# Attention products as whole probabilities times one block plus two masked corrections, with joined statistics and contiguous moving runs

### Which function is being tuned?

```
def _L0_attn_ref(x, w_lin):                    # H=16, K=31, P=30, R=16
    w = jnp.einsum('btc,fc->btf', x, w_lin).reshape(B, T, H, K)
    w = jax.nn.softmax(w, axis=-1).transpose(0, 2, 1, 3)
    kidx = s_idx - t_idx + P
    we = jnp.where((kidx >= 0) & (kidx < K), take_along_axis(w, clip(kidx, 0, K - 1), -1), 0)
    out = jnp.einsum('bhts,bhsr->bhtr', we, x.reshape(B, T, H, R).transpose(0, 2, 1, 3))
    return out.transpose(0, 2, 1, 3).reshape(B, T, C)

x = x + _layernorm(_L0_attn_ref(_layernorm(x), w_lin))
x = x + _layernorm(_L0_ffn_ref(_layernorm(x), ...))
```

### What does the change do?

The first product takes the whole, unmasked `probs` times the block before (`xbd[e]`, 5 groups of 16 columns, the last with the ones). VectorE makes one masked copy `am[..., 0]` (the places that belong to the query's own block), times the next block; ScalarE makes its negated copy `am[..., 1]`, times the block before, which takes the wrong part out again. So a block and group has three products (80, 64 and 64 columns) for two (68 columns). The ring's unused place is now set to -1e30 ahead of the exponential by two GpSimd memsets per taps step (`pads`). `xbd` keeps the 16 channels of a head next to each other. The aggregating instructions are replaced by two VectorE instructions on joined statistics (`joined`), and the scales on GpSimd take six instructions for four. The host no longer permutes the channels of x.

```diff
-        xbd = sb("xbd", [P, 2, CB + 1, MW, NG])
-        am = sb("am", [P, 2, NG, CB, 2, J])
-        mask = sb("mask", [P, 2, J])
+        xbd = sb("xbd", [P, 2, CB + 1, HS + 1, NG, HC])
+        am = sb("am", [P, 2, CB * NG, 2, J])
+        mask = sb("mask", [P, J])
...
-                    sp.dma_start(xbd[32 * k:32 * k + 32, q, :, HC * k:HC * k + HC, :].rearrange("p b r g -> p b (r g)"),
+                    sp.dma_start(xbd[32 * k:32 * k + 32, q, :, k].rearrange("p b g r -> p b (g r)"),
...
+            def pads(n):
+                q = n % 2
+                po.wait_ge(s["sub_ok"], n * 2 + 6)
+                for u in range(2):
+                    pad = (n % NPR * 2 + u + 1) % J
+                    nc.gpsimd.memset(ew[:, q, u].rearrange("p g k r -> p (g k) r")[:, :, pad:pad + 1], -1e30).then_inc(s["pad_ok"], 1)
+
+            def scales(n, q, total_, apart_, by, rstd_, shift_, k, lo, hi):
+                part = slice(lo, hi)
+                nc.gpsimd.tensor_tensor(apart_[:, q, part], apart_[:, q, part], apart_[:, q, part], ALU.mult).then_inc(s[f"var{k}_ok"], 1)
+                nc.gpsimd.tensor_scalar(by[:, q, part], total_[:, q, part, 1], -1.0 / 64, 4 * EPS, ALU.mult, ALU.add).then_inc(s[f"var{k}_ok"], 1)
+                po.wait_ge(s[f"var{k}_ok"], n * 3 + 2)
+                nc.gpsimd.tensor_tensor(by[:, q, part], by[:, q, part], apart_[:, q, part], ALU.add).then_inc(s[f"var{k}_ok"], 1)
+                po.wait_ge(s[f"var{k}_ok"], n * 3 + 3)
+                nc.gpsimd.tensor_tensor(by[:, q, part], by[:, q, part], neg_half[:, 0:hi - lo], ALU.pow).then_inc(s[f"dev{k}_ok"], 1)
                 po.wait_ge(s[f"dev{k}_ok"], n + 1)
-                nc.gpsimd.tensor_tensor(shift_[:, q, lo:hi], shift_[:, q, lo:hi], rstd_[:, q, lo:hi], ALU.mult).then_inc(s[f"norm{k}_ok"], 1)
+                nc.gpsimd.tensor_tensor(rstd_[:, q, part], by[:, q, part], by[:, q, part], ALU.add).then_inc(s[f"norm{k}_ok"], 1)
+                nc.gpsimd.tensor_tensor(shift_[:, q, part], total_[:, q, part, 0], by[:, q, part], ALU.mult).then_inc(s[f"norm{k}_ok"], 1)
...
+                at(h, i - 1, pads)
...
-                for u in range(2):
-                    wait_apart(ve, s["ve_passed"], s["st_ok"], n * 2 + u + 1)
-                    nc.vector.bn_aggr(mv[:, q, u], st[:, q, u]).then_inc(s["mv_ok"], 1)
+                ve.wait_ge(s["st_ok"], n * 2 + 2)
+                joined(st, total, apart, q, slice(0, 2), "sum_ok")
+
+            def joined(st_, total_, apart_, q, part, ok):
+                nc.vector.scalar_tensor_tensor(total_[:, q, part], st_[:, q, part, 1:3], -1.0, st_[:, q, part, 4:6],
+                                               ALU.mult, ALU.subtract).then_inc(s[ok], 1)
+                nc.vector.tensor_tensor(apart_[:, q, part], st_[:, q, part, 1], st_[:, q, part, 4], ALU.subtract).then_inc(s[ok], 1)
+
+            def joined23(h, i):
+                if i < NCH:
+                    ve.wait_ge(s["st2_ok"], (h * NCH + i) * 2 + 2)
+                if i >= 2:
+                    ve.wait_ge(s["st3_ok"], (h * NCH + i - 2) * 2 + 2)
+                joined(st2, total2, apart2, i % 2, slice(0 if i < NCH else 2, 4 if i >= 2 else 2), "sum2_ok")
...
-                for g in range(NG):
+                H = CB // 2 * NG
+                for t in range(2):
                     nc.vector.tensor_tensor(
-                        am[:, q, g],
-                        probs[:, bass.ds(i * CB, CB), g, None, :].to_broadcast([P, CB, 2, J]),
-                        mask[:, None].to_broadcast([P, CB, 2, J]), ALU.mult).then_inc(s["am_ok"], 1)
+                        am[:, q, t * H:(t + 1) * H, 0],
+                        probs[:, bass.ds(i * CB + t * (CB // 2), CB // 2)].rearrange("p b g j -> p (b g) j"),
+                        mask[:, None].to_broadcast([P, H, J]), ALU.mult).then_inc(s["am_ok"], 1)
...
+                den = pso_pair[q][:, :, 0:NG * MW].rearrange("p t (g w) -> p t g w", g=NG)[:, :, :, SLOT_C:SLOT_C + HS]
+                ve.wait_ge(s["pso_full"], n + 3)
+                nc.vector.reciprocal(rs[:].rearrange("p t (k g) -> p t g k", g=NG), den).then_inc(s["rs_ok"], 1)
+                ve.wait_ge(s["rs_ok"], n + 1)
+                for t in range(2):
...
-                for t in range(2):
-                    m = n * 2 + t
-                    wait_apart(ve, s["ve_passed"], s["st2_ok"], m + 1)
-                    nc.vector.bn_aggr(mv2[:, q, t], st2[:, q, t]).then_inc(s["mv2_ok"], 1)
...
-                for t in range(2):
-                    wait_apart(ve, s["ve_passed"], s["st3_ok"], n * 2 + t + 1)
-                    nc.vector.bn_aggr(mv2[:, n % 2, 2 + t], st3[:, n % 2, t]).then_inc(s["mv3_ok"], 1)
+                    nc.vector.bn_stats(st2[:, n % 2, 2 + t], x2[:, n % 2, t]).then_inc(s["st3_ok"], 1)
...
+                if 0 <= i - 1 < NCH + 2:
+                    joined23(h, i - 1)
...
+            def negative(n):
+                H = CB // 2 * NG
+                for t in range(2):
+                    act.wait_ge(s["am_ok"], n * 2 + t + 1)
+                    half = am[:, n % 2, t * H:(t + 1) * H]
+                    nc.scalar.activation(half[:, :, 1], half[:, :, 0], ACT.Copy, scale=-1.0).then_inc(s["nam_ok"], 1)
...
+                at(h, i + 1, negative)
...
-                for g in range(NG):
-                    pe.wait_ge(s["am_ok"], n * NG + g + 1)
-                    for side in range(2):
+                if n % NCH == 0 and t == 0:
+                    pe.wait_ge(s["probs_ok"], (n // NCH + 1) * J)
+                for term in range(3):
+                    if term == 1:
+                        pe.wait_ge(s["am_ok"], n * 2 + t + 1)
+                    if term == 2:
+                        pe.wait_ge(s["nam_ok"], n * 2 + t + 1)
+                    width = HS + 1 if term == 0 else HS
+                    for g in range(NG):
                         for b in range(CB // 2):
                             e = t * (CB // 2) + b
-                            ins = nc.tensor.matmul(pso[q][t][J * b:J * b + J, g * MW:(g + 1) * MW],
-                                                   am[:, q, g, e, side], xbd[:, q, e + side, :, g],
-                                                   start=(g == 0 and side == 0), stop=(g == NG - 1 and side == 1),
+                            a = probs[:, n % NCH * CB + e, g] if term == 0 else am[:, q, e * NG + g, term - 1]
+                            ins = nc.tensor.matmul(pso[q][t][J * b:J * b + J, g * MW:g * MW + width * HC],
+                                                   a, xbd[:, q, e + (term == 1), 0:width, g, :],
+                                                   start=(g == 0 and term == 0), stop=(g == NG - 1 and term == 2),
                                                    skip_group_check=True)
...
-    ring = ring.reshape(HEADS, 2 * J, HS, NG, HC).swapaxes(3, 4).reshape(HEADS, 2 * J, C)
```

More of the change, by code:

```diff
@@ L28 @@
 SLOT_C = C // HS
-MW = SLOT_C + HS
+MW = SLOT_C + HC
 CB = 8
@@ L48, in wait_apart, with build_program @@
     eng.sem_inc(passed, 1)
-def build_program(nc, x, xp, wd, gw, wsh, wdn, we, out):
+def build_program(nc, x, wd, gw, wsh, wdn, we, out):
     first_d = nc.dram_tensor("first_stores", [8, P, 4], F32).ap()
@@ L83, in build_program @@
         sh = Shared(nc, sems, split, turned, ynt_d, shgate, pb)
-        attention(nc, x, xp, wd, gw, wsh, wdn, split, raw, rows, sems, turned, sh, xn_d, yn_d, ynt_d, x2_d, ident, ones, neg_half, eps, logits, top, banks, pb)
+        attention(nc, x, wd, gw, wsh, wdn, split, raw, rows, sems, turned, sh, xn_d, yn_d, ynt_d, x2_d, ident, ones, neg_half, eps, logits, top, banks, pb)
         work = Area(ctx, nc, "work", 3 * 8192)
@@ L164, in skewed, with attention @@
         step(i, i % 2)
-def attention(nc, x, xp, wd, gw, wsh, wdn, split, raw, rows, sems, turned, sh, xn_d, yn_d, ynt_d, x2_d, ident, ones, neg_half, eps, logits, top, banks, pb):
-    x_blk = xp.rearrange("(h u) (b j) c -> h (u b) j c", h=HALVES, j=J)
+def attention(nc, x, wd, gw, wsh, wdn, split, raw, rows, sems, turned, sh, xn_d, yn_d, ynt_d, x2_d, ident, ones, neg_half, eps, logits, top, banks, pb):
+    x_blk = x.rearrange("(h u) (b j) c -> h (u b) j c", h=HALVES, j=J)
     x_nat = x.rearrange("a (n p) c -> (a n) p c", p=P)
@@ L185, in attention @@
         st = sb("st", [P, 2, 2, 6])
-        mv = sb("mv", [P, 2, 2, 2])
+        total = sb("total", [P, 2, 2, 2])
+        apart = sb("apart", [P, 2, 2])
+        spread_by = sb("spread_by", [P, 2, 2])
         rstd = sb("rstd", [P, 2, 2])
@@ L197, in attention @@
         av = sb("av", [P, 2, 2, C])
-        st2 = sb("st2", [P, 2, 2, 6])
-        mv2 = sb("mv2", [P, 2, 4, 2])
+        st2 = sb("st2", [P, 2, 4, 6])
+        total2 = sb("total2", [P, 2, 4, 2])
+        apart2 = sb("apart2", [P, 2, 4])
+        spread_by2 = sb("spread_by2", [P, 2, 4])
         rstd2 = sb("rstd2", [P, 2, 4])
@@ L202, in attention @@
         x2 = sb("x2", [P, 2, 2, C])
-        st3 = sb("st3", [P, 2, 2, 6])
         yn = sb("yn", [P, 2, 2, C])
```

(61 more changed lines are left out.)

### Where does the old version spend its time?

The page is one execution under the profiler, slowest core; times in us unless marked ns, Lnnn a source line. Parts: engine busy times, 40 slices in busy tenths (PEclk is TensorE's granted clock), DMA queues, the critical chain, the costliest instruction groups (busy, mean ns, idle before and its releaser), DMA issues.

```text
span 1026.9 us, 26709 instructions
## 1 busy us (share of the span) xinstructions
PE 948.8 (92%) x9256; PEld 836.0 (81%) x9256; DVE 841.0 (82%) x2182; ACT 525.1 (51%) x1213; POOL 563.0 (55%) x811
## 2 busy tenths in 40 slices
PE   4997899799789978899999999999999999999995
PEld 3786788687678866678888889999999888888884
DVE  4997998788799866888888578888888688888888
ACT  4893345678334444434333555555555355445552
POOL 3451555622055440047887466666564388786774
PEclk9998999899899969999999999999999999999998
DMA  5633578733268851022231375565667546755654
GB/s 156 183 114 72 168 218 257 238 114 114 67 172 217 250 183 65 22 81 88 88 90 60 95 176 173 180 176 178 178 178 160 189 132 223 224 179 184 188 176 154
DMA packets 155809, 158.16 MB, mean 154 GB/s; under 512 B 52528, under 2 KB 135600, under 8 KB 155696
## 3 DMA queue, kind: packets, MB, share of 16 engines
q1 hardware_dynamic: 137648, 113.98, 36.2%
q0 software_dynamic: 13056, 35.67, 13.2%
q10 hardware_dynamic: 4992, 6.95, 2.3%
HBM read 91.90 MB, written 64.63 MB: 152 GB/s over the span
## 4 chain that ended last, share of the span: by engine, by line
PE 35%; DVE 18%; ACT 4%; issue 2%; DMA 1%; POOL 1%; SPq 0%; DVEq 0%; POOLq 0%; ACTq 0%
PE bank L1244 11%; PE bank L781 10%; PE bank L797 5%; PE bank L1260 5%; PE bank L1229 3%; DVE hf L761 3%; DVE hl L767 2%; DVE in_blk L1065 2%; ACT hh L744 2%; DVE in_blk L1064 2%; PE bank L1253 1%; DVE cx L1490 1%; DVE el L1072 1%; DVE cff L1442 1%; DVE cff L1447 1%
## 5 line engine op out<-in xcount | busy, mean ns | idle before, releaser
L836 POOL DMA_INDIRECT xg<-yn_scratch,ids x144 | 137.7, 956 | 87.8 <-PE bank L1229 68.0
L1381 POOL DMA_INDIRECT cy<-expert_rows,slots x128 | 140.2, 1095 | 57.3 <-issue 37.3
L781 PE MATMUL bank<-yh,gh 128*128 128x512 f32 x352 | 141.8, 403 | 11.5 <-DVE hf L761 11.5
L744 ACT ACTIVATE hh<-hf 128x512 fp32r<-128x512 f32 x96 | 60.7, 633 | 177.6 <-DVE hf L761 177.6
L660 PE MATMUL bank<-xbd,am 128*32 128x68 f32 x4096 | 138.3, 304 | 13.4 <-DMA xbd<-xn_scratch 8.1
L781 PE MATMUL bank<-yh,gl 128*128 128x512 f32 x352 | 141.6, 402 | 0.0
L781 PE MATMUL bank<-yl,gh 128*128 128x512 f32 x352 | 140.3, 399 | 0.0
L660 PEld LDWEIGHTS bank<-xbd,am 128*32 128x32 f32 x4096 | 122.9, 130 | 21.0 <-issue 10.0
L938 POOL TENSOR_SCALAR in_row<-col,row_f 128x128 bf16<-128x128 bf16 x128 | 92.8, 741 | 77.4 <-DVE row_f L1049 49.9
L797 PE MATMUL bank<-dh,hh 128*128 128x256 f32 x384 | 108.8, 289 | 3.0 <-DVE hh L767 2.7
L797 PE MATMUL bank<-dl,hh 128*128 128x256 f32 x384 | 105.7, 280 | 0.0
(11 more groups left out here) (185 smaller groups left out, 2623.8 us busy)
## 6 DMA issues: line engine op xcount, KB each, us to landing
expert_rows<-yo SPq DMA_DIRECT2D x144, 128.0 KB
xbd<-xn_scratch SPq DMA_DIRECT2D x128, 72.0 KB, 2.4
xt<-xp SPq DMA_DIRECT2D x32, 256.0 KB, 2.9
xn_scratch<-xn SPq DMA_DIRECT2D x64, 128.0 KB, 2.8
xr<-x SPq DMA_DIRECT2D x32, 256.0 KB, 3.7
x_scratch<-x SPq DMA_DIRECT2D x32, 256.0 KB, 3.7
yn_scratch<-yn SPq DMA_DIRECT2D x32, 256.0 KB, 3.7
ynt_scratch<-ynt SPq DMA_DIRECT2D x32, 256.0 KB, 4.6
```

Source lines behind the costliest of these rows:

```text
L744: self.nc.scalar.activation(self.hh[0:f, g], self.hf[0:f, k], ACT.Copy).then_inc(self.s["hh_ok"], 1)
L781: ins = self.nc.tensor.matmul(self.pb[2 * k + half][:], w[:, c, col:col + P], y[:, n % 2, c, :], start=(j == 0), stop=(j == 5))
L836: return nc.gpsimd.indirect_dma_start(out=to, out_offset=None, in_=yn_d.rearrange("n p c -> (n p) c"), in_offset=bass.IndirectOffsetOnAxis ...
L1381: nc.gpsimd.indirect_dma_start(out=y[:, r, t, j], out_offset=None, in_=yg_d, in_offset=bass.IndirectOffsetOnAxis(ap=slots[:, 2 * unit + t, ...
```

### How fast was the old version?

| | before |
|---|---|
| time, median of 3 | 1023.7 us (1021.46 to 1030.9) |
| profiled execution: time, span | 1028.7 us, 1026.9 us |
| TensorE matmul, weight load | 948.8 us (92%), 836.0 us (81%) |
| VectorE | 841.0 us (82%) |
| ScalarE | 525.1 us (51%) |
| GpSimd | 563.0 us (55%) |
| product matmuls (L660) | 4096 records, 90.6 to 363.1 us from the span's start |

### What happened to the run time?

Change in run time: +4.6%.

The changed kernel takes 1074.0 us (1069.18 to 1075.74) against 1025.4 us before, a ratio of 1.046 with a 95% interval of 1.040 to 1.053: 49 us slower. Nearly all of it is lost before the products of the second half end. The first product starts at 96.3 us for 90.6 before (5.7 us later); the first products stage, up to the first wait for ScalarE's `ynt` behind it, takes 115.2 us for 96.2; the taps stage between takes 86.2 us for 84.3; the second products stage, up to the router behind its last product, takes 113.0 us for 92.3. At that router the changed kernel is 47.2 us behind (410.6 us for 363.4).

The account below looks back on a forecast made before the run. TensorE, VectorE and a GpSimd-ScalarE loop together fill a 5.82 us products step. Loop 7 to 13 us, memsets perhaps 3, added records between free and 50 us, nearer free: about 16 us more, 1040 us, range 1016 to 1078.

Parts of the forecast that it names:

- the sum for TensorE: Products steps: 192 records for 128, priced by pace per record; left open, from no added cost to 50 us lost.
- fixed cost: TensorE products: each record costs a fixed time, so 64 added records take some 1.9 us a step, 50 us in all.
- the strided reading: TensorE products: the stride slows records; runs of 16 words give about 20 ns, 192 records costing what 128 did.
- The second answer: TensorE products: the stride, not a fixed cost, sets the records' pace; the forecast expected something between, nearer this.
- its 20 ns: TensorE products: pace of a record expected with runs of 16 words, against 33 or 29 ns before.
- The loop of GpSimd and ScalarE: Products stages: six scales instructions for four lengthen the 5.8 us loop by 0.3 to 0.6 us, 7 to 13 us in all.
- VectorE's relief buys nothing: Products steps: VectorE sheds about 1.2 of 2.47 us masked copying and small aggregates; no gain alone, as TensorE and loop stay.
- The memsets ahead of the exponential: Taps stages: two memsets between subtraction and exponential cost perhaps 3 us in all.

### Why the prediction had the sign right and the size wrong

The forecast was 16 us more, 1040 us, with a range of 1016 to 1078; measured were 49 us more, 1074.0 us.

**The main cause is the supply of TensorE's instructions.** The change gives a products step three products per block and group for two, 192 matmul records for 128. With a weight load for each record and 12 others that makes 408 TensorE instructions for 280. The trace of the changed kernel shows TensorE stopped every 128 records or a multiple of that, each with its weight load, in the middle of groups and with no semaphore to wait for; its instruction queue carries 94 packets for 78, 16 more for 4096 more instructions, 256 each. All 17 stops of the first products stage from 109 us on end 1.28 to 1.50 us after a packet of that queue has landed. A packet's worth takes about 4.5 us where the stops follow each other, so 408 instructions need 7.2 us, and a step took 7.40 us (5.82 before). With the third product left out the kernel took 1046.6 us, 27 us less than the 1074.0 of the whole change; with it kept but cut to 16 of its 64 columns it took 1070.3 us, 4 us less, which is within the spread. So most of the cost lies in the instructions and not in the columns. Nor is it the clock: with the third product left out the granted clock was lower (0.73 from 120 to 190 us, for 0.91 in the whole change from 120 to 200 us), and the kernel was faster. The Trainium skill, page "Runtime: NRT & Kernel Launch", section "Instruction fetch mechanics", says that instructions come in blocks of 256 which the sequencer fetches by DMA while the current one runs, and that crossing a block is mostly hidden. The trace agrees on the 256; that it is hidden held before the change, with some 5.3 us of work in a block (5.82 us for 280 instructions), and not with the 2 to 4 us of work that the changed kernel has between most stops.

**The step of the prediction that failed** is the sum for TensorE. It asked whether a record has a fixed cost, which would make 50 us, or is slowed by the strided reading, which would make the added records free, and priced a step as records times pace. The second answer was right, and so was its 20 ns, which no row then gave: with the runs of 16 words alone put into the kernel before, 64 records of 80 columns passed in 1.31 us for 2.19, some 20 ns each, and the trace of the whole change has those of 64 columns at 17 ns. The Trainium skill, page "SBUF — State Buffer", section "Specifications (TRN2)", says that a read wants two hits in each 16-byte line for full bandwidth; the stride of 4 float32 words gave one, and both traces agree with it. But records that pass in half the time use up their instructions in half the time, and nothing in the sum asked how fast these come: the wait for instructions stood at nothing and costs 27 us. By accident the result, 49 us, lies next to the 50 us of the fixed cost, whose mechanism was wrong: that price came from the pace of the strided records, and 22 us of the 49 belong to the loop below.

**The loop of GpSimd and ScalarE** was forecast rightly as longer, through six instructions of GpSimd for four, but at 0.3 to 0.6 us a step or 7 to 13 us in all. It became 0.7 to 0.9 us a step (6.50 us from one scales to the next in an undisturbed turn of the whole change, 6.71 us with the third product left out, 5.8 us before), and 22 us where nothing hides it. Beside the stops most of it is hidden: with the aggregating instructions and the four-instruction scales put back alone, the kernel took 1067.3 us and its steps still 7.42 us (7.40 in the whole change). With the third product left out and the old scales put back together, it took 1024.6 us. Of the 49 us, taking the third product away first, 27 us go with the stops and 22 us with the longer statistics.

**That VectorE's relief buys nothing** held: its busy time fell from 841 to 794 us and turned into waits, and with the third product left out and the old scales put back, which keeps half the masked copying, the time is that of the kernel before. Its first product starts 4 us later, so that a gain of a few us is not excluded.

**The memsets ahead of the exponential** were put at 3 us. The first product starts 5.7 us later, and 4.3 us of that went when the scales alone were shortened, which stand in the same GpSimd queue. With the scales shortened and the third product left out, which leaves the taps stage the same, it started at 95.0 us, so this part is known to no better than 3 us; the memsets alone were not taken out.

The 4.5 us of a block are mostly not transfer. In the same stretch of the changed kernel's trace a packet takes 0.9 to 2.0 us, TensorE goes on 1.3 to 1.5 us after it has landed, and the next packet starts only 1.1 to 3.3 us after TensorE has gone on. Open is what sets this last delay. The shortest intervals from stop to stop (3.6 to 3.7 us) lie where the DMA engines were busy 27 to 30% of the time, the longest (5.0 to 5.6 us) where it was 75 to 87%; whether the other DMA traffic lengthens the fetch was not tried.

### What carries over to other kernels?

Where a stage consists of many short matmuls, price TensorE three ways: what the records stream, what their semaphores wait for, and how many instructions the step issues against how fast they arrive; divide the engine's instructions by the packets of its instruction queue, and look for gaps marked "issue" at equal counts of instructions. A faster record brings that limit nearer, so more but cheaper instructions can lose; whether merging products pays was not tried here. Where several engines all seem to fill a step, trace the closed loop that has exactly the step's period, and expect the gain of a cure to depend on which other limit is still in place.

### What did the runs show of the hardware?

The stride of the moving operand set the pace of the short float32 products, and the time did not show it: 64 records took 2.19 us with a stride of 4 words and 1.31 us in runs of 16, with more columns, in kernels of 1025 us both. The clock can fall behind a stop: after the stop of 2.61 us before 162.54 us the granted clock was 0.58 over the next 4 us, close to the lower of its levels (1.2 of 2.4 GHz), and 64 records of 64 columns took 1.93 us for 1.08 at the full clock. The windows of the changed kernel (stretch, busy us and records of PE, PEld, DVE, ACT and POOL, granted clock, DMA share, GB/s):

```profile
155.00:162.50 7.50, 4.94 (x206) 4.40 (x199) 4.08 (x11) 3.92 (x10) 4.75 (x11) 1.00 0.60 179
162.80:166.90 4.10, 4.10 (x107) 3.93 (x104) 3.22 (x9) 2.78 (x8) 0.34 (x1) 0.58 0.39 86
167.00:171.00 4.00, 3.97 (x147) 3.52 (x144) 2.57 (x6) 1.51 (x6) 3.43 (x8) 1.00 0.86 271
```
